# Layer 0 of a graph network adds into two tables in DRAM instead of four

## The edit

There are two tables, `SUMS = 2`, and tile k of a group goes into table k modulo 2. The semaphore of a table counts two transfers per group, and an issue waits for the second last transfer. Two tables are cleared, loaded back and summed. The place and row buffers of a slot still wait for the group four before.

```diff
--- before.py
+++ after.py
@@ -45,6 +45,8 @@
 AHEAD = 8
 FAR = 1 << 20
 SPARE = NPAD
+SUMS = 2
+TURN = G // SUMS
 LASTW = N - P
 
 
@@ -68,7 +70,7 @@
         q_table = [dram(f"q_table{i}", (NPAD, D)) for i in range(2)]
         xs_table = [dram(f"xs_table{i}", (NPAD, GW)) for i in range(2)]
         xd_table = [dram(f"xd_table{i}", (NPAD, GW)) for i in range(2)]
-        agg_table = [dram(f"agg_table{k}", (NPAD + P, D)) for k in range(G)]
+        agg_table = [dram(f"agg_table{k}", (NPAD + P, D)) for k in range(SUMS)]
         rel_table = dram("rel_table", (EPAD,))
 
 
@@ -150,7 +152,7 @@
         sources = [nodebuf[:, 4096 + k * G * P:4096 + (k + 1) * G * P].bitcast(I32) for k in range(SLOTS)]
 
         zeros = nodebuf[:, 0:NPAD + P]
-        agg_rows = [nodebuf[:, k * NPAD:(k + 1) * NPAD].rearrange("p (b f) -> p b f", f=D) for k in range(G)]
+        agg_rows = [nodebuf[:, k * NPAD:(k + 1) * NPAD].rearrange("p (b f) -> p b f", f=D) for k in range(SUMS)]
         stats = [sb(f"stats{i}", [P, 4, 6]) for i in range(4)]
         mv = [sb(f"mv{i}", [P, 4, 2]) for i in range(4)]
         std = [sb(f"std{i}", [P, 4]) for i in range(4)]
@@ -286,7 +288,7 @@
         s_firsts = sem("firsts_capped")
         s_rel = sem("rel_table_stored")
         s_spare = sem("spare_rows_numbered")
-        s_clear = [sem(f"agg_table_cleared{k}") for k in range(G)]
+        s_clear = [sem(f"agg_table_cleared{k}") for k in range(SUMS)]
         s_agg = [sem(f"agg_rows_landed{c}") for c in range(len(CHUNKS))]
 
         SP, DVE = mybir.EngineType.SP, mybir.EngineType.DVE
@@ -345,7 +347,7 @@
                    **per_group("hotT_squared hotT_ready z_ready rated summed logit_ready squared hot_ready msg_ready sums_ready"))
         SEND = {**SPREAD, **per_group("hot_ready spread_used matched place_ready within_ready off_ready "
                                       "merged merged_copied"),
-                "rows_sent": [16 * NG] * G, "sources_landed": [16 * TURNS] * SLOTS}
+                "rows_sent": [16 * NG * TURN] * SUMS, "sources_landed": [16 * TURNS] * SLOTS}
         a_send, att0, gat0, gat1, att1 = shared("edge", [SEND, ATT, GAT, GAT, ATT])
         a_att, a_gat = [att0, att1], [gat0, gat1]
         NCH = len(CHUNKS)
@@ -401,7 +403,7 @@
             sp.dma_start(rows_f[:, 4], a["edge_weight"].rearrange(by_rows, q=QUARTERS, r=ROWS)).then_inc(s_meta, 16)
             sp.dma_start(first_i[0:1, :], a["dst"][1:1 + P * (TILES - 1) + 1:P].rearrange("(o t) -> o t", o=1)).then_inc(s_meta, 16)
             sp.wait_ge(s_pool, 1)
-            for k in range(G):
+            for k in range(SUMS):
                 sp.dma_start(agg_table[k].rearrange("(p r) f -> p (r f)", p=P), zeros).then_inc(s_clear[k], 16)
 
             def load_rest():
@@ -454,10 +456,10 @@
                              .to_broadcast([P, G * P])).then_inc(a_send.sources_landed[s].sem, 16)
                 fetch_window(a_send, a["x"], i, s)
             turns(sp, fetch_sources, load_rest)
-            for k in range(G):
-                sp.wait_ge(a_send.rows_sent[k].sem, a_send.rows_sent[k].base + 16 * NG)
+            for k in range(SUMS):
+                sp.wait_ge(a_send.rows_sent[k].sem, a_send.rows_sent[k].base + 16 * NG * TURN)
             for c, (b0, nb) in enumerate(CHUNKS):
-                for k in range(G):
+                for k in range(SUMS):
                     sp.dma_start(agg_rows[k][:, b0:b0 + nb, :],
                                  agg_table[k][b0 * P:(b0 + nb) * P, :].rearrange("(b p) f -> p b f", p=P)).then_inc(s_agg[c], 16)
 
@@ -555,12 +557,12 @@
                 pool.wait_ge(ns.place_ready.sem, ns.place_ready.base + g + 1)
                 pool.wait_ge(ns.merged_copied.sem, ns.merged_copied.base + g + 1)
                 for k in range(G):
-                    if isinstance(i, int) and g == 0:
+                    if g == 0 and k < SUMS:
                         pool.wait_ge(s_clear[k], 16)
-                    reached(pool, ns.rows_sent[k], 16 * g)
+                    reached(pool, ns.rows_sent[k % SUMS], 16 * (TURN * g + k // SUMS))
                     pool.indirect_dma_start(
-                        out=agg_table[k], out_offset=bass.IndirectOffsetOnAxis(ap=place[s][:, k:k + 1], axis=0),
-                        in_=rows[s][:, k * D:(k + 1) * D], in_offset=None, compute_op=ALU.add).then_inc(ns.rows_sent[k].sem, 16)
+                        out=agg_table[k % SUMS], out_offset=bass.IndirectOffsetOnAxis(ap=place[s][:, k:k + 1], axis=0),
+                        in_=rows[s][:, k * D:(k + 1) * D], in_offset=None, compute_op=ALU.add).then_inc(ns.rows_sent[k % SUMS].sem, 16)
             for g in range(NG):
                 send(*divmod(g, SLOTS))
 
@@ -751,8 +753,8 @@
             def copy_merged(i, s):
                 ns, g, par = a_send, SLOTS * i + s, s % 2
                 act.wait_ge(ns.merged.sem, ns.merged.base + g + 1)
-                for k in range(G):
-                    reached(act, ns.rows_sent[k], 16 * (g - SLOTS + 1))
+                for k in range(SUMS):
+                    reached(act, ns.rows_sent[k], 16 * TURN * (g - SLOTS + 1))
                 nc.scalar.copy(rows[s][:, 0:G * D], psA[par][:, 0:G * D]).then_inc(ns.merged_copied.sem, 1)
 
             def copy_sums(c):
@@ -915,8 +917,8 @@
                 V.scalar_tensor_tensor(off[par][:, :], within[par][:, :], 1.5, to_spare[:, bass.ds(G * g, G)],
                                        ALU.is_gt, ALU.mult).then_inc(ns.off_ready.sem, 1)
                 dve.wait_ge(ns.off_ready.sem, ns.off_ready.base + g + 1)
-                for k in range(G):
-                    reached(dve, ns.rows_sent[k], 16 * (g - SLOTS + 1))
+                for k in range(SUMS):
+                    reached(dve, ns.rows_sent[k], 16 * TURN * (g - SLOTS + 1))
                 V.tensor_tensor(place[s][:, :], off[par][:, :], src_f[:, bass.ds(G * g, G)], ALU.add).then_inc(ns.place_ready.sem, 1)
 
             def attention(n):
@@ -1305,12 +1307,12 @@
             def sum_tables(c):
 
                 b0, nb = CHUNKS[c]
-                pe.wait_ge(s_agg[c], 16 * G)
+                pe.wait_ge(s_agg[c], 16 * SUMS)
                 reached(pe, n_ag.copied, c - 1)
                 for j in range(nb):
-                    for k in range(G):
+                    for k in range(SUMS):
                         last = mm(psQ[c % 2][:, j * P:(j + 1) * P], agg_rows[k][:, b0 + j, :], ident[:, :],
-                                  start=k == 0, stop=k == G - 1)
+                                  start=k == 0, stop=k == SUMS - 1)
                 last.then_inc(n_ag.summed.sem, 1)
 
             def project_sums(z, b):
```

## What the kernel has to compute

```python
edge_index = jnp.stack([src, dst])
# layer 0: row = src, col = dst, vals = edge_weight
support = x @ W
msgs = support[col] * vals[:, None]
out = jax.ops.segment_sum(msgs, row, num_segments=N)
x = layernorm(x + out + b)
# layers 1 to 3 (attention, two GATv2 layers, attention) follow
```

## Where the time went without the edit

| | before |
|---|---|
| time, median of 3 executions | 3528.18 us (3522.94 to 3533.16) |
| profiled execution: its own time, its span | 3523.55 us, 3521.6 us |
| layer 0's accumulating transfers, first and last issue | 37.2 us, 833.2 us |
| GpSimd busy from 400 to 600 us | 167.6 of 200 us |
| VectorE, ScalarE, TensorE busy there | 53.6, 58.3, 125.3 us |
| granted TensorE clock there | 0.56 of full speed |
| DMA rate from 0 to 25 us | 335 GB/s |
| DMA rate from 400 to 600 us | 105 GB/s |

### Profiler output for the unedited kernel

One profiled execution on the slowest core, in us unless ns is written; L12 is line 12 of the kernel. 1 busy time (PEld: TensorE's weight loads), 2 busy tenths in 40 slices (PEclk: granted clock), 3 DMA queues, 4 the chain that ended last, 5 costly groups with the idle time before them and its releaser, 6 DMA issues.

```text
span 3521.6 us, 60019 instructions
## 1 busy us (share of the span) xinstructions
PE 2408.0 (68%) x13958; PEld 2077.8 (59%) x13958; DVE 1871.7 (53%) x5490; ACT 1663.6 (47%) x3850; POOL 2299.9 (65%) x2115
## 2 busy tenths in 40 slices
PE   3656666664777777785678777467777766777777
PEld 3555555554566666663567666356666645666666
DVE  2222222222467776543566667246766665777763
ACT  2332232231456665333465666346566555665652
POOL 4888888884477777304777773277777507777770
PEclk8565555556899999777887887778888778999996
DMA  8666666664455555205666662466666315555551
GB/s 223 108 106 106 103 104 107 104 91 92 141 155 157 154 158 154 71 0 136 163 154 150 160 157 64 109 161 155 154 155 156 94 38 164 156 158 154 158 150 31
DMA packets 555984, 449.88 MB, mean 128 GB/s; under 512 B 106504, under 2 KB 474678, under 8 KB 555318
## 3 DMA queue, kind: packets, MB, share of 16 engines
q0 software_dynamic: 126464, 191.83, 26.8%
q1 hardware_dynamic: 429366, 256.33, 26.7%
HBM read 395.04 MB, written 52.38 MB: 127 GB/s over the span
## 4 chain that ended last, share of the span: by engine, by line
POOL 23%; issue 11%; PE 8%; DVE 6%; DMA 5%; ACT 1%; DVEq 0%; SPq 0%; POOLq 0%; ACTq 0%
POOL nodebuf L584 13%; POOL rowbuf L548 6%; POOL rowbuf L584 4%; DMA nodebuf<-xs_table,src_idx 2%; PE psA L1346 2%; DMA rowbuf<-kv_table,idx 1%; PE psA L1350 1%; PE psQ L1358 1%; DVE nodebuf L1007 1%; DMA xd_table<-rowbuf 1%; PE psQ L1466 1%; DVE nodebuf L899 1%; DVE msg L990 1%; DVE msg L952 1%; PE psA L1428 0%
## 5 line engine op out<-in xcount | busy, mean ns | idle before, releaser
L548 POOL DMA_INDIRECT rowbuf<-kv_table,idx x832 | 805.5, 968 | 325.0 <-issue 235.6
L584 POOL DMA_INDIRECT nodebuf<-xs_table,src_idx x608 | 592.2, 974 | 376.4 <-DMA xd_table<-rowbuf 191.7
L561 POOL DMA_INDIRECT agg_table<-rowbuf,place x416 | 658.2, 1582 | 170.0 <-issue 120.7
L1268 PE MATMUL psQ<-winbuf,hotT 128*128 128x128 f32 x2496 | 422.2, 321 | 298.6 <-ACT hotT L629 245.9
L1268 PEld LDWEIGHTS psQ<-winbuf,hotT 128*128 128x128 f32 x2496 | 363.8, 224 | 380.6 <-issue 324.0
L629 ACT COPY hotT<-psT 128x512 f32<-128x512 f32 x312 | 182.5, 585 | 832.3 <-PE psT L1258 819.3
L613 ACT ACTIVATE hot<-iota,dst_rel 128x128 f32<-128x128 f32 x1664 | 525.5, 387 | 12.7 <-PE psQ L1358 12.5
L1286 PE MATMUL psA<-hot,msg 128*128 128x128 f32 x1664 | 356.5, 298 | 114.2 <-DVE msg L952 109.8
L899 DVE TENSOR_TENSOR nodebuf<-nodebuf,psA 128x256 f32 x832 | 349.0, 419 | 53.9 <-issue 3.8
L1346 PE MATMUL psA<-nodebuf,ident 128*128 128x260 f32 x608 | 213.6, 485 | 222.9 <-DMA nodebuf<-xs_table,src_idx 220.8
L1286 PEld LDWEIGHTS psA<-hot,msg 128*128 128x128 f32 x1664 | 265.0, 200 | 152.8 <-DVE nodebuf L899 104.1
(11 more groups left out here) (227 smaller groups left out, 4218.0 us busy)
## 6 DMA issues: line engine op xcount, KB each, us to landing
winbuf<-xd_table SPq DMA_DIRECT2D x832, 65.0 KB
winbuf<-q_table SPq DMA_DIRECT2D x832, 64.0 KB
nodebuf<-in_src SPq DMA_DIRECT2D x104, 256.0 KB, 3.7
winbuf<-in_x SPq DMA_DIRECT2D x416, 64.0 KB
prod<-rel_table SPq DMA_DIRECT2D x104, 256.0 KB
score<-rel_table SPq DMA_DIRECT2D x104, 256.0 KB
rowbuf<-kv_table,idx POOLq DMA_INDIRECT x832
nodebuf<-xs_table,src_idx POOLq DMA_INDIRECT x608
```

Source lines behind the costliest of these rows:

```text
L548: pool.indirect_dma_start(out=rows[s][:, k * width:(k + 1) * width], out_offset=None, in_=table, in_offset=bass.IndirectOffsetOnAxis(ap=id ...
L561: pool.indirect_dma_start(out=agg_table[k], out_offset=bass.IndirectOffsetOnAxis(ap=place[s][:, k:k + 1], axis=0), in_=rows[s][:, k * D:(k ...
L584: pool.indirect_dma_start(out=slot[:, k, :], out_offset=None, in_=xs_table[n][:, :], in_offset=bass.IndirectOffsetOnAxis(ap=src_idx[:, G * ...
L1268: last = mm(psQ[par][:, k * D:(k + 1) * D], hotT[par][:, k, :], window[s][:, k, :], start=True, stop=True)
```

## A guess before measuring

GpSimd was taken to set the pace of layer 0's send loop, one issue every 1.85 us. 3528 + 56 for late issues - 22 saved = 3562 us; predicted 3560 us, range 3500 to 3630.

## On the chip

Change in run time: +3.2%.

| | before | two tables |
|---|---|---|
| time, median of 4 executions | 3526.31 us | 3636.90 us (3630.07 to 3645.48) |
| ratio, with 95% interval | | 1.0316 (1.0288 to 1.0343) |
| span of the profiled execution | 3521.6 us | 3629.6 us |
| start of the span to the first accumulating issue | 37.2 us | 29.3 us |
| first to last accumulating issue (the send loop) | 796.1 us | 925.5 us |

The kernel became 111 us slower. In the profiled executions the four stretches account for all of the 108.0 us: -7.8 at the start, +129.4 in the loop, -14.4 at the end of layer 0, +0.8 in all that follows. The two savings come to 22.2 us, where 22 were forecast. The loop lost more than twice what was forecast.

What follows compares the result with a forecast made beforehand.

Steps and rivals of the forecast that it cites:

- The two savings: Start and end of layer 0: fewer clears and fewer summing matmuls save 22 us together.
- one landing time for all transfers: Layer 0's send loop: a transfer lands 3.4 us after its issue began in the median, 3.2 least, 5.2 most.
- The wake-up time: Send loop: 0.58 us to wake GpSimd makes two issues take 3.98 instead of 3.71 us, costing about 56 us.
- the forecast's rival: Send loop: wake-up hides in the 0.30 us gap, savings alone remain, 3506 us; chance of over 0.3% faster 0.21.
- Two clears fewer: Start: the first matching's load queues behind four clears; 3.4 MB less at 335 GB/s saves about 10 us.
- half the summing matmuls: End of layer 0: a chunk's 32 summing matmuls take 3.84 us; half of them over 25 blocks save 12 us.

## Looking back

### Why the prediction was wrong

**The main cause of the outcome.** With two tables an accumulating issue waits for the transfer that began 3.71 us before it, and in every group the second and third tile's transfers land 4.49 and 4.26 us after their issue began, since the group's loads of sources and windows, 512 KB, move beside them. The fourth tile waits for the second, and the next group's first tile for the third: after the first 20 issues GpSimd's pauses beyond the usual gap add up to 85.6 us in front of fourth tiles, 36.5 in front of first tiles and 0.4 in front of the others. When these loads were shrunk to one row or partition each, all transfers landed at 3.26 to 3.28 us and the send loop fell from 925.5 to 821.6 us: 103.9 of the 129.4 us that it had grown by. A second, smaller cause is that the first issue of a group starts 0.76 us after the landing that it waits for, and a fourth one 0.27: with an instruction put in, so that the landing's wait stands in the first issue itself, and the loads still shrunk, the loop took 790.8 us, less than the 796.1 of the kernel before.

**The step that failed: one landing time for all transfers.** The prediction took the median, 3.4 us, as the landing of every transfer, and supported it with the row numbers for the next group, which stood ready 3.49 us after an issue had begun. That event waits for a group's fourth tile, which is one of the two fast ones. In the same trace of before the medians by tile were 3.30, 4.07, 4.35 and 3.38 us; a median over two fast and two late classes of equal size falls at the top of the fast one. The maximum of 5.2 us stood in the row and should have been followed up: 3.71 us of room lies between the classes. Stepping through the landings of before, each issue starting at the later of 1.857 us after the last one and 0.27 us after the landing that it waits for, gives 109 us more for the last 396 issues; with 0.76 us for first tiles it gives 140. The measured growth over these issues was 123 us. With 3.4 us for all of them and 0.27 it gives nothing.

**The wake-up time.** For the time from the end of a wait to the start of the issue, the forecast put in 0.58 us for all issues, half way between the usual gap of 0.30 and the 0.86 us from the end of ScalarE's copy to the very first issue. Counted from the landing it is 0.76 us for the first tile of a group, and 0.27 for the others that were held up, nearly all of them fourth tiles; the 0.86 us were read from a first tile too. In the forecast's own arithmetic this was what made the loop slower, 56 us, so its direction came out right partly by luck, through a wrong size: 0.27 us and 3.4 us fit into 3.71, and the forecast's rival, a loop that keeps its pace, would have followed.

**The savings.** Two clears fewer were to bring 10 us and brought 7.8; half the summing matmuls were to bring 12, and the end of layer 0 became 14.4 us shorter. TensorE's busy time there fell by 12.0 us (47.25 to 35.24) as forecast; the first sums also began 2.4 us sooner after the last issue (6.98 instead of 9.35 us), as two tables are loaded instead of four. That the sum comes to 22.2 us as forecast is partly luck, as one part missed by 2 us down and the other by 2 us up. The savings were outweighed by the loop's 129.4 us.

**What the depth is worth.** With four tables and a wait for the third last transfer the kernel took 1.0014 times the time of before (1.0000 to 1.0028). The room of 5.57 us that this gives lies above the late landings (4.49 and 4.26 us in the median), that of 3.71 us below. So the loss is a threshold that two of a group's four transfers pass, and it reaches the end of the kernel in full because GpSimd sets the pace of this loop.

**Where the late transfers lose their time, and what stays open.** By the packet records of the changed kernel they start late: 2.95 us after the start of the issue, 128 of the 128 row packets of a first or fourth tile have begun, but only 19 of a second tile's (medians). A packet itself takes no longer, 86 ns in the mean of the loop, and 89 with the loads shrunk. So the wait lies ahead of the packets. What holds them back, the engines' time for the loads' packets or the memory behind these, was not told apart; shrinking the loads takes both away.

### What to carry to other kernels

When a change shortens the distance between a transfer and the one that waits for it, compare the new distance with the landing times by position in the loop, not with the median: take each one from its semaphore, and look at which loads are issued beside it. Where several waits stand before one issue, the one that ends last should be in the issue itself, with the others in an instruction ahead of it; but a gain there shows only where no other wait of the loop takes it over.

### What the hardware showed that was not expected

Transfers from different queues slow each other down here, and the mean load of the DMA engines hides it. In the loop of the changed kernel their mean busy share was 0.54, but the loads come in bursts. From the end of its issue to its landing, a second or third tile's transfer had 302 or 271 KB of other transfers started beside it, in the mean, and the share was 0.71 or 0.76; for a first or fourth tile it was 10 or 20 KB, and 0.44 or 0.47. That costs about 1 us of landing time (4.49 and 4.26 us, against 3.28 and 3.27 with the loads shrunk). The Trainium skill, page "DMA: Bandwidth & Descriptors", section "Issuing engines are not separate DMA queues", says that transfers started by SyncE or GpSimd run on the same 16 DMA engines and interleave there; the landings of 4.49 us with the loads and 3.28 without agree with it.

The wait of an accumulating issue ended 0.27 us before its start where it stood in the issue itself, and 0.76 us where it stood in an instruction ahead of it, each the median of the issues that were held up. The instruction ahead held two waits; that it is this instruction, and not the place in the group, shows in the first tiles, which came down to 0.27 us when the landing's wait was moved into the issue.

The end of layer 0 took 42.3 us in the profiled execution of the changed kernel and 51.0 us in that of the same kernel with split waits, with the same instructions on TensorE. The windows of the two (us; busy time and instructions of PE, PEld, DVE, ACT and POOL; granted clock; DMA share; GB/s):

```profile
955.00:998.00 43.00, 35.24 (x212) 28.95 (x212) 13.84 (x66) 12.70 (x31) 2.26 (x2) 0.86 0.29 80
```

```profile
945.00:997.00 52.00, 43.92 (x212) 36.80 (x212) 13.83 (x66) 12.81 (x31) 2.23 (x3) 0.70 0.24 66
```

The granted clock was 0.86 in one and 0.70 in the other, and TensorE needed 35.24 and 43.92 us for its 212 matmuls. With the loads shrunk and the waits left together it was 0.70 too, and the end took 50.8 us. The send loop ahead of it has the same matmuls in both. Some 9 us of any comparison of single executions of this kernel can come from there.
